# Attention kernel: one head in four stores its rounded probabilities as bytes and transposes byte pairs

**Trace summary.** How to read it: one execution, slowest core, us unless ns; L and a number is a source line. 1 busy time by engine, 2 the same in 40 slices (tenths; PEclk the granted TensorE clock), 3 DMA queues, 4 the chain that set the end, 5 groups by cost and what they waited for, 6 DMA issues and landing times. The chain is left out here.

```text
span 1363.8 us, 21049 instructions
## 1 busy us (share of the span) xinstructions
PE 1084.3 (80%) x7227; PEld 453.7 (33%) x7244; DVE 1093.7 (80%) x2017; ACT 904.3 (66%) x1525; POOL 551.7 (40%) x392
## 2 busy tenths in 40 slices
PE   4999997478777887777878788677777876499997
PEld 2455454123232332332323323222233323244443
DVE  1878878888889889888898888889989884567766
ACT  0332332488677877777777777777877773488886
POOL 0000000355548566483664845748458564000000
PEclk9999998556676655656566565765665656699999
DMA  4110100599999999999999999999999996800001
GB/s 161 47 46 31 46 31 0 120 192 179 173 187 184 194 178 182 180 176 169 191 178 172 183 189 181 182 187 167 191 190 185 187 178 121 300 17 32 31 1 62
DMA packets 560142, 191.04 MB, mean 140 GB/s; under 512 B 535984, under 2 KB 542128, under 8 KB 560048
## 3 DMA queue, kind: packets, MB, share of 16 engines
q1 hardware_dynamic: 551152, 163.88, 64.4%
q0 software_dynamic: 7936, 23.08, 5.8%
q10 hardware_dynamic: 960, 2.88, 0.6%
HBM read 40.89 MB, written 14.68 MB: 41 GB/s over the span
## 5 line engine op out<-in xcount | busy, mean ns | idle before, releaser
L804 ACT ACTIVATE prob<-scores,bias,stats 128x1024 uint16<-128x1024 f32 (+2 forms) x512 | 611.8, 1199 | 212.5 <-DVE bias L754 211.9
L641 PE MATMUL scores<-k3T,q3T 96*128 96x512 bf16 x1024 | 465.2, 564 | 195.0 <-ACT prob L804 188.3
L743 DVE TENSOR_REDUCE least<-scores 128x1 f32<-128x1024 f32 (+1 forms) x256 | 291.5, 1139 | 6.5 <-PE scores L641 3.1
L750 DVE TENSOR_REDUCE least<-scores 128x1 f32<-128x512 f32 x256 | 176.3, 689 | 91.3 <-PE scores L641 89.7
L641 PEld LDWEIGHTS scores<-k3T,q3T 96*128 96x128 bf16 x1024 | 82.8, 112 | 475.9 <-ACT prob L804 431.6
L740 DVE TENSOR_REDUCE least<-scores 128x1 f32<-128x512 f32 (+1 forms) x256 | 194.0, 758 | 9.2 <-PE scores L641 8.7
L601 PE MATMUL misc<-probT,vint 128*32 128x128 f16 x4096 | 129.3, 304 | 6.2 <-DMA probT<-prob 5.3
L558 POOL TENSOR_SCALAR w_sig<-w_in 128x768 f32<-128x768 f32 x32 | 88.9, 2779 | 105.6 <-DMA x_scratch<-x 66.5
L601 PEld LDWEIGHTS misc<-probT,vint 128*32 128x32 f16 x4096 | 96.5, 136 | 104.2 <-issue 94.1
L754 DVE CUSTOM_DVE_ANT_0 moved<-least,stats 128x3 f32<-128x3 f32 x256 | 108.1, 422 | 9.0
L552 POOL DMA_DIRECT2D w_in<-in_L_ffn_w_gating_dram x32 | 17.6, 550 | 215.0 <-DMA bp<-in_L_xattn_bp_dram 215.0
(11 more groups left out here) (112 smaller groups left out, 1395.3 us busy)
## 6 DMA issues: line engine op xcount, KB each, us to landing
w_in<-in_L_ffn_w_gating_dram POOLq DMA_DIRECT2D x32, 256.0 KB, 5.7
ctx_in<-in_ctx_dram SPq DMA_DIRECT2D x16, 256.0 KB, 2.7
x_in<-in_x_dram SPq DMA_DIRECT2D x16, 256.0 KB, 2.8
xres<-in_x_dram SPq DMA_DIRECT2D x16, 256.0 KB, 3.7
w_in<-in_L_ffn_w_linear_dram POOLq DMA_DIRECT2D x32, 128.0 KB, 5.8
probT<-prob SPq DMA_TRANSPOSE x256, 4.8
wg_scratch<-w_out POOLq DMA_DIRECT2D x32, 128.0 KB, 2.3
x_scratch<-x POOLq DMA_DIRECT2D x16, 256.0 KB, 4.7
```

Source lines behind the costliest of these rows:

```text
L641: nc.tensor.matmul(banks(T, u, 1), q3T[0:PARTS * HD, h, :], k3T[0:PARTS * HD, h, u * BANK:(u + 1) * BANK], start=True, stop=True).then_inc ...
L743: nc.vector.tensor_reduce(least[:, T % 2, 1:2], banks(T, n, 3 - n), axis=AX_X, op=ALU.max, negate=True).then_inc(s_least, 1)
L750: nc.vector.tensor_reduce(least[:, T % 2, 2:3], banks(T, 3, 1), axis=AX_X, op=ALU.max, negate=True).then_inc(s_least, 1)
L804: nc.scalar.activation(prob[:, T % PBUF, u * BANK:(u + n) * BANK], banks(T, u, n), ACT.Exp, bias=bias[:, T % PBUF:T % PBUF + 1], scale=sta ...
```

**Old kernel.**

| what | value |
|---|---|
| median of 3 runs | 1372.94 us (1367.14 to 1380.21) |
| the profiled execution's own time | 1365.59 us, span of its trace 1363.8 us |
| projections, 0 to 260 us | PE busy 212.0, DVE 190.8, ACT 75.0 |
| attention, 300 to 675 us (375 us) | PE busy 293.0, DVE 327.5, ACT 285.0, POOL 224.9; DMA share 1.00; granted PE clock 0.61 |
| attention, 675 to 1050 us (375 us) | PE busy 295.2, DVE 326.6, ACT 285.9, POOL 228.6; DMA share 0.99; granted PE clock 0.61 |
| feed-forward, 1130 to 1364 us | PE busy 192.0, DVE 145.6, ACT 166.3 |
| tiles between 300 and 1050 us | 216 of the 256 |

**Task.**

```
# x, ctx: 2048 tokens x 512; 16 heads of 32; one attention over all 2048 tokens
q = fq_sym((layernorm(x) @ Wq + bq) / sqrt(32))     # 127 steps per head and token
k = fq_sym(ctx @ Wk + bk)                            # the same
v = fq_sym(ctx @ Wv + bv)                            # 127 steps per channel
p = softmax(q @ k.T)
p = fq_unsigned(p)       # s = max(row)/255; round(p/s) in 0..255, times s
x = x + (p @ v) @ Wp + bp
x = x + ffn(layernorm(x))      # fp8-rounded gate, up and down products
```

**Patch.** Every fourth tile (`PAIRED`, the last of its group) is stored as bytes. Its transpose then moves 1024 words of 16 bits for each query, each word a pair of bytes, into a new buffer `wordsT`. VectorE makes two blocks of 16-bit words from each block of pairs, one with the low bytes (bitwise and) and one with the high bytes (shift right), in the place in `probT` where the tile lay before. The product with the values then waits for the split. So that a pair holds the same row of two neighbouring blocks of keys, the keys of these heads are stored interleaved in `k3T`, which makes two ScalarE copies out of each one in the projections.

```diff
+                        heads = ps_kT[b][0:PARTS * HD, :, :].rearrange("p (g j) r -> p g j r", j=GROUP)
-                        nc.scalar.copy(k3T[0:PARTS * HD, b * HB:(b + 1) * HB, bass.ds(n * P, P)],
-                                       ps_kT[b][0:PARTS * HD, :, :]).then_inc(s_k3T, 1)
+                        nc.scalar.copy(k_group[0:PARTS * HD, 2 * b:2 * b + 2, 0:PAIRED, bass.ds(n * P, P)],
+                                       heads[:, :, 0:PAIRED, :]).then_inc(s_k3Tn, 1)
+                        nc.scalar.copy(k_pair[0:PARTS * HD, 2 * b:2 * b + 2, PAIRED, bass.ds(c, 1), :, p].rearrange("p g c r -> p g (c r)"),
+                                       heads[:, :, PAIRED, :]).then_inc(s_k3T, 1)
...
+        wordsT = sb("wordsT", [P, 2, NT // 2, P], U16)
...
+        words = probT[:, :, :, :, :].rearrange("p g j k q -> p (g j k q)").bitcast(U16).rearrange(
+            "p (g j c e q) -> p g j c e q", g=GROUPS_KEPT, j=GROUP, e=2, q=P)
...
-                    wait(sp, s_pv, G - GROUPS_KEPT + 1)
-                    sp.dma_start_transpose(probT[:, G % GROUPS_KEPT, j, :, :], probh[:, j, :]).then_inc(s_probT[j], 16)
+                    if j == PAIRED:
+                        wait(sp, s_words, G - 1)
+                        sp.dma_start_transpose(wordsT[:, G % 2, :, :], prob[:, j, 0:T_PAIRS]).then_inc(s_probT[j], 16)
+                    else:
+                        wait(sp, s_pv, G - GROUPS_KEPT + 1)
+                        sp.dma_start_transpose(probT[:, G % GROUPS_KEPT, j, :, :], probh[:, j, :]).then_inc(s_probT[j], 16)
...
-                        for j in range(GROUP):
+                        for j in range(PAIRED):
                             pe.wait_ge(s_probT[j], 16 * (G + 1))
+                        pe.wait_ge(s_words, G + 1)
...
+                def split_words(G):
+
+                    dve.wait_ge(s_probT[PAIRED], 16 * (G + 1))
+                    wait(dve, s_pv, G - GROUPS_KEPT + 1)
+                    nc.vector.tensor_scalar(words[:, G % GROUPS_KEPT, PAIRED, :, 0, :], wordsT[:, G % 2, :, :], 0xFF, None,
+                                            ALU.bitwise_and)
+                    nc.vector.tensor_scalar(words[:, G % GROUPS_KEPT, PAIRED, :, 1, :], wordsT[:, G % 2, :, :], 8, None,
+                                            ALU.logical_shift_right).then_inc(s_words, 1)
+
                 def jobs(t, h):
 
+                    if h % GROUP == 2 and NG * t + h // GROUP > 0 and NG * t + h // GROUP <= NG * NT:
+                        split_words(NG * t + h // GROUP - 1)
...
-                    nc.scalar.activation(prob[:, T % PBUF, u * BANK:(u + n) * BANK], banks(T, u, n), ACT.Exp,
+                    kept = prob8 if T % PBUF == PAIRED else prob
+                    nc.scalar.activation(kept[:, T % PBUF, u * BANK:(u + n) * BANK], banks(T, u, n), ACT.Exp,
```

More of the change, by code:

```diff
@@ L49 @@
 GROUPS_KEPT = 3
+PAIRED = 3
+T_PAIRS = T // 2
 PBUF = 4
@@ L126, in projections @@
         s_khi, s_krest, s_kmid, s_klo = sem("k_hi"), sem("k_rest"), sem("k_mid"), sem("k_lo")
-        s_kT_ps, s_k3T = sem("k_transposed_in_psum"), sem("k_transposed")
+        s_kT_ps, s_k3T, s_k3Tn = sem("k_transposed_in_psum"), sem("k_transposed"), sem("k_transposed_natural")
+        k_group = k3T[:, :, :].rearrange("p (g j) k -> p g j k", j=GROUP)
+        k_pair = k3T[:, :, :].rearrange("p (g j) (c r e) -> p g j c r e", j=GROUP, r=P, e=2)
         s_vf, s_vmax = sem("v_biased"), sem("v_max")
@@ L185, in _, with k_columns @@
                 act.dma_start(bq[:, :], A_bq.partition_broadcast(P)).then_inc(s_bias, 16)
-                def k_columns(n):
+                def k_columns(c, n, p):
                     for b in range(2):
                         act.wait_ge(s_kT_ps, n * 2 + b + 1)
-                        nc.scalar.copy(k3T[0:PARTS * HD, b * HB:(b + 1) * HB, bass.ds(n * P, P)],
-                                       ps_kT[b][0:PARTS * HD, :, :]).then_inc(s_k3T, 1)
+                        heads = ps_kT[b][0:PARTS * HD, :, :].rearrange("p (g j) r -> p g j r", j=GROUP)
[3 more added lines that the diff above has]
+                                       heads[:, :, PAIRED, :]).then_inc(s_k3T, 1)
                 def k_parts(n, p):
@@ L214, in body @@
                     if started:
-                        k_columns(n - 2)
+                        k_columns(i - 1, n - 2, p)
                     if started or n > 0:
@@ L223, in _ @@
                         body(i, i * 2 + p, p)
-                k_columns(NT - 2)
+                k_columns(NT // 2 - 1, NT - 2, 0)
                 k_parts(NT - 1, 1)
-                k_columns(NT - 1)
+                k_columns(NT // 2 - 1, NT - 1, 1)
             @block.tensor
@@ L473, in attention @@
         probh = prob[:, :, :].rearrange("p b k -> p (b k)").bitcast(FP16).rearrange("p (b k) -> p b k", b=PBUF)
+        prob8 = prob[:, :, :].rearrange("p b k -> p (b k)").bitcast(U8).rearrange("p (b k) -> p b k", b=PBUF)
+        words = probT[:, :, :, :, :].rearrange("p g j k q -> p (g j k q)").bitcast(U16).rearrange(
+            "p (g j c e q) -> p g j c e q", g=GROUPS_KEPT, j=GROUP, e=2, q=P)
         s_scores = sem("scores_ready")
+        s_words = sem("pairs_split")
         s_least, s_bias = sem("row_least"), sem("bias_ready")
```

**After the run.** Run time went up by 3.8%.

The changed kernel takes 1423.18 us (median of 4 runs, 1419.64 to 1429.58), the kernel before 1371.62 us beside it: a ratio of 1.0384, 95% interval 1.0334 to 1.0435. The change costs 51.6 us. The profiled executions are 1426.41 us after (span 1424.5) and 1365.59 us before (span 1363.8), so the two traces stand 60.7 us apart, somewhat more than the medians.

A forecast was written before the change was run, and what follows sets the result against it. VectorE was taken to bound attention; 48 x (1.35 - 0.35) = about 48 us for splits, 1 or 2 us for copies and 0 us for DMA relief, yet summed as 1373 + 45 = 1418 us, range 1385 to 1455.

The forecast's parts named there:

- What bounds the kernel: Attention: VectorE bounds it, about 3.1 us of work in a 3.47 us tile, idling only 0.36 us a tile.
- Relief of the DMA engines: Attention's transposes: halving every fourth relieves engines that are full but hold up nobody, counted as 0 us.
- The strongest way to the other side: Attention: DMA engines set the pace; an eighth off 3.1 us per tile, ending at 1330 us; faster by over 1%: 0.13.
- Cost of a split: VectorE, 64 times: two passes over 1024 words per group, 0.9 to 1.4 us plus GpSimd's delay, about 1.35 us.
- delay by GpSimd: VectorE's split in attention: held up by GpSimd at SBUF, some 0.2 us more, judged from the bias instruction's 422 ns mean.
- What idle time swallows: VectorE in attention: 0.36 us of each split fills idle time, and behind head 10 all of it does.
- adding 45: Final sum for the whole kernel: 1373 + 45 = 1418 us.
- Which splits are free: Attention behind head 10: the whole split fills idle time, as TensorE's projection makes VectorE wait 2.35 us there.
- The other 48: Attention's splits not behind head 10: 48 x (1.35 - 0.35) = about 48 us.
- Copies in the projections: Projections: the split copies add 1 or 2 us at most, as ScalarE idles there.

**Why the prediction was right.**

**Main cause.** The change puts two more passes over 1024 words into VectorE for each group of four tiles (together a split), and VectorE sets the pace of attention. The passes took 97.3 us in 64 splits and made VectorE busy 86.3 us longer; in the traces 25.6 us of that filled idle time and 60.7 us lengthened the run. By the medians the kernel went from 1371.6 to 1423.2 us. With these passes alone added to the kernel before, bytes and short transposes left out, it took 1424.5 us; with the passes taken out of the changed kernel and all else kept, 1364.8 us.

**What bounds the kernel: right.** VectorE was said to be the bound, with 91.3 us of idle time before the last reduction. That fell to 72.1 us. When GpSimd's rounding of the weights was left out of the kernel before, the bias instruction fell from 422 to 232 ns, VectorE was busy 47.0 us less, and the kernel took 1328.0 us, 42 us less.

**Relief of the DMA engines, counted as 0 us: nearly right.** Halving every fourth transpose, with the byte storage and the interleaved keys, brought 5 us (ratio 0.9943, 0.9911 to 0.9975). The sound argument was that a transpose lands 4.8 us after its issue while its buffer is wanted some 10 us later; the DMA share of 1.00 misled. The strongest way to the other side was that the DMA engines set the pace. The run with whole transposes and the passes refutes it: it is no slower than the changed kernel. (The 3.1 us of transposing per tile in that rival is in none of the rows shown.)

**Cost of a split, about 1.35 us: near by luck.** Measured were 97.3 / 64 = 1.52 us. The forecast took the middle between 1.4 us of work, if 16-bit words go no faster than 32-bit ones, and 0.9 us, if they go twice as fast, and added 0.2 us of delay by GpSimd. The work is 0.84 us: a pass that nobody holds up takes 0.42 us for 1024 words, the faster of the two cases. Delay by GpSimd is the rest, 0.68 us, more than three times the forecast. The term that was wrong in size is that delay, taken from the mean of one short bias instruction. A split has two instructions; GpSimd's next one starts between them, and the second pass ends only after it: 1.48 us behind head 2, where GpSimd adds the bias of the projection to the residual, 2.02 us behind head 6, where it subtracts in the rounding. The work was put too high and the delay too low, and the two errors nearly cancel. With the rounding left out of both kernels the change costs 19.7 us instead of 51.6.

The Trainium skill, "SBUF — State Buffer", section "Who interferes with whom", says that VectorE in a two-port mode, or with two inputs in SBUF while GpSimd reads SBUF, and GpSimd exclude each other for a whole instruction. This trace agrees: the pass of 2.02 us ends 0.28 us after GpSimd's instruction, and GpSimd's own took 1.95 us behind the first pass instead of 1.80. That the passes, which have one input, run in a two-port mode is inferred from this; no row names the mode.

**What idle time swallows: put too high.** The forecast let 0.36 us of each split fill idle time and let the 16 splits behind head 10 vanish, some 39 us of 64 x 1.35 = 86 us; in the traces 25.6 of 86.3 us were filled. Its own terms then make 48 us and 1 or 2 us for the copies, 1422 or 1423 us in all. The 1418 us comes from adding 45, for which it gives no reason; the measured 1423.2 us lies where the terms add up, though two of them were wrong in size.

**Which splits are free: open.** The splits behind head 10 were said to vanish in a wait for TensorE's projection: from before to after the time to the next tile went from 4.60 to 4.71 us there. But against the changed kernel without the passes it went from 4.13 to 4.71 us. The other 48 were given 1.0 us each. In fact they differ: from before to after 1.58 us behind head 6, 0.68 us behind head 2, where part of the wait was there before, in the bias instruction of head 3 (1.23 us in the mean of 16 blocks before, 0.50 after), and 0.41 us behind head 14. Other heads shifted as well, by -0.63 to +0.65 us, and the per-head figures are no exact account. Heads 2 and 6 cost most whichever kernel is the base.

**Copies in the projections, 1 or 2 us: nothing was seen of them.** The first exponential did not move (255.95 and 255.54 us).

**What to carry to other kernels.**

An engine group that is shown busy all the time need not be the bound: here the DMA engines had a share of 1.00, and transposes landed after 4.8 us where some 10 us were allowed. Compare landing time with the time allowed before paying another engine to relieve it. When work is moved to VectorE, price it as instructions, not as elements, and look at what GpSimd runs at the very place in the block. Here a pass of 0.42 us took up to 2.02 us and in the kernel before a bias instruction of 0.22 us up to 2.02 us, beside GpSimd instructions, and GpSimd's subtraction started between two passes in a row. Such waits are shown as busy time of the waiting engine, so a mean well above the smallest duration (1004 ns against 408, 422 against 220) is the sign to look for.

**What the hardware showed that was not expected.**

- The DMA share went above 1. The windows view of the kernel before without rounding, 300 to 1050 us:

```profile
300.00:1050.00 750.00, 604.82 (x4967) 232.71 (x4968) 640.68 (x1225) 597.27 (x989) 112.53 (x168) 0.63 1.06 190
```

  The kernel before shows 1.00 there with 217 transposes issued, this one 1.06 with 225. A share of 1.00 was no ceiling.
- Bitwise and, and shift, on 16-bit words take about as long for 1024 elements as a VectorE instruction on fp32 takes for 512: 0.42 us against the 427 ns of this row of the kernel before:

```profile
L352 DVE TENSOR_SCALAR kf<-kf 128x512 f32<-128x512 f32 x16 | 6.8, 427 | 0.5
```

  The Trainium skill, "VectorE: DVE Perf Modes", section "The perf-mode tier table (the rule you actually need)", gives single-source operations in SBUF on bf16 twice the rate of those on fp32; this trace agrees for these two operations on unsigned words.
- Storing the exponential as bytes costs ScalarE nothing here: a piece of 128x1024 takes 1198 ns as bytes and 1199 ns as 16-bit words, in the same trace.
